# A graph network's last stage: weighted one-hots on two engines, a part of the reciprocals gathered, and a longer ring of rows

## The chip, the cores and the metric

The kernel runs on one core of a Trainium2 chip. The metric is the time of one execution on the device, in microseconds. A core has five engines with a queue of instructions each: TensorE (PE in the profile; its weight loads are PEld), VectorE (DVE), ScalarE (ACT), GpSimd (POOL) and SyncE (SP, which here only issues transfers and passes on semaphores). A row whose engine ends in q (DVEq, SPq) is about the engine's queue: register operations, loads of a value into a register, semaphore instructions and issued transfers.

## The reference

There are 12500 nodes with 128 features and 200000 edges, sorted by their destination. First come three layers of message passing, then a graph attention; each is followed by a layer norm of the input plus the result (or of the previous x plus the attention's result).

```
hi, hj = h[src], h[dst]
e      = leaky_relu(concat(hi, hj) @ w, 0.2) @ a
exp_e  = exp(e)
denom  = segment_sum(exp_e, src)
att    = exp_e / denom[src]
out    = segment_sum(hi * att, dst)
x      = layernorm(x + out)
```

The last stage, which the change is about, computes `att` and `out`.

## The kernel before

The edges are taken 128 at a time as a *row* (a partition for each edge). The nodes are taken 128 at a time as a *window*. A row that has edges of two windows is used twice, so there are T = 1664 *tiles*, each a pair of a row and a window. Sixteen tiles are a turn (104 turns), eight are a half or *group* (208 groups). For a tile, the edges' rows are summed into the window's nodes by one matmul: its weights are a *one-hot* matrix (edge by node of the window, 1 where the edge's destination is that node), and its moving operand is the row. `tile_row` holds the window and the row number of each tile; each engine reads the eight of a group into registers (`load_tiles`, line 376).

In the last stage the one-hot isn't 1 but the edge's attention weight, `exp_e / denom[src]`. One group goes this way:

- **Looking up the reciprocals.** `denom` is summed per source node as a 128 x 98 matrix (node within its chunk by chunk) and inverted (`rden`), then split into three bfloat16 parts (`rden_3`). ScalarE's queue loads the low 7 bits of the source numbers of a group, broadcast over the partitions (`load_lo`, line 824). VectorE compares them with the partition's number (`hot_lo`, lines 1416 to 1421), TensorE multiplies by the three parts (`look_up`, lines 1044 to 1051, 24 matmuls a group), and VectorE picks, from the 98 chunks, the one of the edge's high bits, with a sum (`weights_of`, L1428, eight times a group). Line L1434 multiplies by the exponentials and so makes the eight weights.
- **The weighted one-hots.** GpSimd makes all eight of a group, one `tensor_scalar` each (`weigh_half`, lines 680 to 689, L688): compare the columns' numbers with the edge's node number `rel_now`, and multiply by the weight. Each waits until its buffer `hot[:, j, :]` was used by the group before. ScalarE copies `rel_now` for it (`prepare`, lines 828 to 837).
- **The sums.** TensorE multiplies, two tiles in a PSUM bank (`sum_half`, L1062), with a wait for the bank, for the one-hot and for the row. VectorE adds each result to the node's sum `agg` (`add_tile`, L1226); each add waits until the one before it is complete.
- **The rows.** They come back from DRAM (`x1_of`) in order, through a ring of 16 (`slots` in `rows`, a slot being 257 floats wide of which 128 are used), four at a time. SP issues the loads and declares rows as arrived, half by half (`stream_turn`, lines 564 to 575).

The order of VectorE's work is written out: in a turn of the loop, for both halves, `weights_of` of group g+1, `hot_lo` of g+3, then `add_half` of g. TensorE's is `sum_half` of g, then `look_up` of g+2. SP's, for each half h of the ring:

```
wait x1_in of half h, twice; sem_inc(arrived, QUAD) each
wait rows_used for the last tile that needs half h
load half h of the next turn (two loads)
```

Of the kernel before, what the change touches and what calls it, by code (L numbers as in the profile page):

```python
# [17 lines left out]
P = 128  # L18
D = 128
# [16 lines left out]
LEFT = ROWS - FULL * TPI  # L36
HALVES = 2 * (FULL + 1)
T = -(-(ROWS + WINS - 1) // TPI) * TPI
TURNS = T // TPI
# [18 lines left out]
HI = CHUNKS  # L58
LAYER_A, LAYER_B = LAYERS, LAYERS + 1
assert EP * EC == E and QROWS >= T and PP * PC == QPAD - E  # L60
assert HALF < LEFT < TPI and QROWS == T

# [26 lines left out]
def gnn(nc, x, src, dst, w1, b1, w2, b2, eps, w, a, out):  # L89
    ctx = ExitStack()  # L90
    with ctx:
# [17 lines left out]
        table_p = nc.dram_tensor("table_p", (NPAD, ROW), f32).ap()  # L109
        x1_of = nc.dram_tensor("x1_of", (QROWS, P, D), f32).ap()  # L110


# [43 lines left out]
        weight = big[:, turn_at + TPI:turn_at + 2 * TPI]  # L156
        rel_now = big[:, turn_at + 2 * TPI:turn_at + 3 * TPI]

        src_r = sb("src_r", [P, QROWS], i32)
# [3 lines left out]
        rows = sb("rows", [P, TPI * ROW], f32)  # L163
        slots = rows[:, :].rearrange("p (t f) -> p t f", t=TPI)
        hot = sb("hot", [P, HALF, P], f32)
        idx_now = sb("idx_now", [P, TPI], i32)
# [183 lines left out]
        weight_ready = sem("weight_ready")  # L350
        rel_kept = sem("rel_kept")
        hot_w_ready = sem("hot_w_ready")
        x1_in = sems("x1_in", TPI // QUAD)
        var_ready = sem("var_ready")
# [84 lines left out]
        def _(sp):  # L439
# [116 lines left out]

            def load_quad(q, turn, n):
                sp.dma_start(slots[:, q * QUAD:q * QUAD + n, 0:D],  # L558
                             x1_of[ds(turn * TPI + q * QUAD, n), :, :].rearrange("r e d -> e r d")).then_inc(x1_in[q], 16)

            for q in range(QUADS):
                load_quad(q, 0, QUAD)

            def stream_turn(turn, last):
                for h in range(2):
                    for q in range(2 * h, 2 * h + 2):
                        sp.wait_ge(x1_in[q], 16 * (turn + 1))
                        sp.sem_inc(arrived, QUAD)  # L568
                    need = sp.value_load(need_row[0:1, ds(2 * turn + h, 1)], min_val=HALF, max_val=T)
                    sp.wait_ge(rows_used, USED + LAYER_B * T + need)  # L570
                    stand_alone(sp)
                    for q in range(2 * h, 2 * h + 2):
                        n = QUAD if not last else min(QUAD, LEFT - q * QUAD)
                        if n > 0:
                            load_quad(q, turn + 1, n)

            with sp.Fori(0, FULL - 1) as i:
                stream_turn(i, False)
            stream_turn(FULL - 1, True)
            for q in range(-(-LEFT // QUAD)):  # L580
                sp.wait_ge(x1_in[q], 16 * (FULL + 1))
                sp.sem_inc(arrived, min(QUAD, LEFT - q * QUAD))
            sp.sem_inc(arrived, SPARE)
# [10 lines left out]
        def _(pool):  # L594
# [85 lines left out]
            def weigh_half(turn, h):  # L680

                pool.wait_ge(weight_ready, 2 * turn + h + 1)
                pool.wait_ge(rel_kept, 2 * turn + h + 1)
                for j in range(HALF):
                    t = h * HALF + j
                    pool.wait_ge(rows_used, LAYER_B * T + turn * TPI + t + 1)
                    stand_alone(pool)
                    pool.tensor_scalar(hot[:, j, :], iota_f[:, :], rel_now[:, t:t + 1], weight[:, t:t + 1],  # L688
                                       ALU.is_equal, ALU.mult).then_inc(hot_w_ready, 1)

            with pool.Fori(0, TURNS) as i:
                for h in range(2):
                    weigh_half(i, h)


        @block.scalar
        def _(act):
# [126 lines left out]
            def load_lo(s, group):  # L824
                act.dma_start(lo_row[:, s, :], lo_rows[ds(group * HALF, HALF), :]
                              .rearrange("(o g) e -> o (g e)", o=1).to_broadcast([P, HALF * P])).then_inc(lo_in[s], 16)
# [12 lines left out]
            act.sem_inc(hot_w_ready, 2 * HALF)  # L839
            for s in range(2):  # L840
# [23 lines left out]
        def _(pe):  # L864
# [179 lines left out]
            def look_up(s, group):  # L1044

                pe.wait_ge(lo_hot_ready, 2 * (group + 1))
                for j in range(HALF):
                    to = ps[4 + 2 * s + j // QUAD][:, (j % QUAD) * HI:(j % QUAD + 1) * HI]
                    for k in range(3):
                        ins = pe.matmul(to, lo_hot[:, s, j * P:(j + 1) * P], rden_3[:, k, :], start=(k == 0), stop=(k == 2))  # L1050
                ins.then_inc(looked_up, 1)

            def sum_half(turn, h):
                group = 2 * turn + h
                tiles = load_tiles(group * HALF, PE_E)
                for j in range(HALF):
                    t = group * HALF + j
                    if j % 2 == 0:
                        pe.wait_ge(bank_free, 3 * T + t + 2)
                    pe.wait_ge(hot_w_ready, 2 * HALF + t + 1)  # L1060
                    wait_row(LAYER_B, tiles[j])
                    pe.matmul(ps[j // 2][:, (j % 2) * D:(j % 2 + 1) * D], hot[:, j, :], rows_of(tiles[j], D),  # L1062
                              start=True, stop=True).then_inc(rows_used, 1)

            pe.wait_ge(rden_ready, 1)
            look_up(0, 0)
            look_up(1, 1)
# [11 lines left out]
        def _(dve):  # L1079
# [316 lines left out]

            own.add(dve.tensor_single_scalar(src_t[:, :], src_t[:, :], 7, ALU.logical_shift_right))
            own.wait()
            dve.tensor_copy(hi_t, src_t[:, :]).then_inc(hi_ready, 1)
# [4 lines left out]
            own.wait()  # L1404
            own.add(dve.tensor_copy(rden_3[:, 0, :], rden))
            own.wait()
            for k in range(1, 3):
                own.add(dve.tensor_tensor(rden, rden, rden_3[:, k - 1, :], ALU.subtract))
                own.wait()
                own.add(dve.tensor_copy(rden_3[:, k, :], rden))  # L1410
                own.wait()
            dve.sem_inc(rden_ready, 1)
            dve.wait_ge(hi_ready, 1)
            dve.wait_ge(exp_kept, TURNS + 1)

            def hot_lo(s, group, lap):

                dve.wait_ge(lo_in[s], 16 * (lap + 1))
                for q in range(2):
                    dve.tensor_scalar(lo_hot[:, s, q * QUAD * P:(q + 1) * QUAD * P], lo_row[:, s, q * QUAD * P:(q + 1) * QUAD * P],  # L1420
                                      node_c[:, 0:1], None, ALU.is_equal).then_inc(lo_hot_ready, 1)

            def weights_of(s, group):

                dve.wait_ge(looked_up, group + 1)
                for j in range(HALF):
                    of = ps[4 + 2 * s + j // QUAD][:, (j % QUAD) * HI:(j % QUAD + 1) * HI]
# [16 lines left out]
            hot_lo(1, 1, 0)  # L1444
            weights_of(0, 0)
            hot_lo(0, 2, 1)
            with dve.Fori(0, TURNS - 2) as i:
                own.enter(i, 2)
                for h in range(2):
                    weights_of(1 - h, 2 * i + h + 1)  # L1450
# [3 lines left out]
            weights_of(1, GROUPS - 3)  # L1454
            hot_lo(1, GROUPS - 1, TURNS - 1)
            add_half(TURNS - 2, 0)
            weights_of(0, GROUPS - 2)
            add_half(TURNS - 2, 1)
            weights_of(1, GROUPS - 1)
            add_half(TURNS - 1, 0)  # L1460
# [32 lines left out]
```

## Time and profile before

| | us |
|---|---|
| median of 3 runs | 9913.05 (9911.86 to 9916.32) |
| profiled execution, its own time | 9915.03 |
| its span, first to last instruction | 9913.0 |
| GpSimd busy | 7363.9 (74%) |
| TensorE busy, matmuls | 6765.6 (68%) |
| VectorE busy | 5036.0 (51%) |
| ScalarE busy | 691.1 (7%) |
| mean granted TensorE clock | 0.628 of full |

The profile is of one execution. Busy shares are of the whole span; the three layers fill it to about 6200 us, the scoring of the edges to about 8220, and the last stage reaches to about 9865, followed by the last norm. So a share for the span says little of the last stage. Idle times in the rows stand before an instruction, with what ended them.

### The profile page before, as it was taken

To read this page: it belongs to the slowest core of one execution; us is meant where nothing else is said; L and a number is where in the kernel's file an instruction comes from. 1 tells how busy PE (TensorE), PEld (TensorE's weight loads), DVE (VectorE), ACT (ScalarE), POOL (GpSimd) and SP (SyncE) were. 2 spreads that over 40 slices of the span, in tenths; PEclk is the share of its full clock that TensorE was granted. 3 is DMA by queue.
4 is the path that set the end of the run, shared out by engine and by line. 5 is a ranking of instruction groups with operands and counts; after the bars stand their busy time and mean duration, and the time that the engine had idled before them with its cause. 6 is when DMAs were issued, how large, how long until landed. Compare 5 with 4: busy or idle time off the path is not lost.

```text
span 9913.0 us, 200391 instructions
## 1 busy us (share of the span) xinstructions
PE 6765.6 (68%) x29626; PEld 5121.7 (52%) x29627; DVE 5036.0 (51%) x20694; ACT 691.1 (7%) x1668; POOL 7363.9 (74%) x8006
## 2 busy tenths in 40 slices
PE   4666666666666666666666667777777778777776
PEld 3444444444444444444444445666767776666664
DVE  3333333343333333433333335777777787666666
ACT  0000000010000000000000001222222220000001
POOL 5777777757777777577777775777777777787886
PEclk6555555565555555555555557898898887777777
DMA  3222222222222222222222223666666764333333
GB/s 87 53 53 53 53 53 53 53 69 53 53 53 53 53 53 53 70 53 53 53 53 53 53 53 96 174 182 180 181 181 182 183 182 116 95 97 94 96 96 94
DMA packets 889258, 883.54 MB, mean 89 GB/s; under 512 B 241058, under 2 KB 707128, under 8 KB 889187
## 3 DMA queue, kind: packets, MB, share of 16 engines
q0 software_dynamic: 225904, 515.07, 20.2%
q1 hardware_dynamic: 597889, 251.76, 9.0%
q10 hardware_dynamic: 65426, 116.27, 4.1%
q8 instruction: 15, 0.25, 0.0%
q14 instruction: 24, 0.20, 0.0%
HBM read 743.81 MB, written 137.14 MB: 89 GB/s over the span
## 4 chain that ended last, share of the span: by engine, by line
POOL 53%; issue 24%; PE 12%; DMA 5%; DVE 2%; SPq 2%; POOLq 1%; ACT 1%; DVEq 0%; ACTq 0%
POOL rows L642 52%; PE psum L1062 7%; PE psum L1050 2%; DMA idx_now<-src_r 2%; DMA rows<-table_p,idx_now 2%; POOL hot L688 1%; SPq L558 1%; PE psum L944 1%; DVE agg L1226 1%; DVE big L1428 0%; POOLq L647 0%; ACT work L858 0%; DMA table_g<-work 0%; SPq L491 0%; PE psum L933 0%
## 5 line engine op out<-in xcount | busy, mean ns | idle before, releaser
L933 PE MATMUL psum<-rows,hot 128*128 x9984 | 3734.2, 496 | 2157.8 <-SPq L489 1627.8
L933 PEld LDWEIGHTS psum<-rows,hot 128*128 128x128 f32 x9984 | 2500.8, 311 | 3391.3 <-issue 3351.6
L1226 DVE TENSOR_TENSOR agg<-agg,psum 128x128 f32 x6656 | 1914.8, 288 | 4111.3 <-PE psum L933 3650.0
L642 POOL DMA_INDIRECT rows<-table_g,idx_now x3126 | 2963.6, 948 | 1066.0 <-issue 951.3
L642 POOL DMA_INDIRECT rows<-table_p,idx_now x1563 | 1524.8, 976 | 488.6 <-issue 451.4
L642 POOL DMA_INDIRECT rows<-in_x,idx_now x1563 | 1480.6, 947 | 476.3 <-issue 476.0
L688 POOL TENSOR_SCALAR hot<-iota_f,big 128x128 f32<-128x128 f32 x1664 | 1322.1, 806 | 325.4 <-DVE big L1434 277.4
L1062 PE MATMUL psum<-rows,hot 128*128 x3328 | 915.5, 403 | 365.8 <-SPq L568 251.9
L1035 PE MATMUL psum<-rows,ident 128*128 x3328 | 822.5, 333 | 343.3 <-SPq L489 339.4
L1062 PEld LDWEIGHTS psum<-rows,hot 128*128 128x128 f32 x3328 | 664.9, 250 | 589.1 <-issue 551.0
L1032 PE MATMUL psum<-big,work 128*128 x3328 | 771.5, 318 | 120.9 <-DVE score L1334 84.7
L1215 DVE TENSOR_TENSOR hot<-iota_f,rel_t 128x512 f32<-128x512 f32 x1248 | 853.9, 684 | 0.1
L1035 PEld LDWEIGHTS psum<-rows,ident 128*128 128x128 f32 x3328 | 585.4, 220 | 451.8 <-issue 403.3
L1334 DVE CUSTOM_DVE_ANT_0 work<-work,a,psum 128x128 f32<-128x128 f32 x1664 | 526.4, 353 | 415.5 <-ACT work L809 410.3
L1032 PEld LDWEIGHTS psum<-big,work 128*128 128x128 f32 x3328 | 587.7, 221 | 153.4 <-issue 148.0
L1326 DVE TENSOR_SCALAR work<-iota_f,hilo,exp_now 128x98 f32<-128x98 f32 x1680 | 574.3, 343 | 0.3 <-ACT exp_now L795 0.3
L1017 PE MATMUL psum<-work 128*128 128x98 f32 x3360 | 523.5, 294 | 2.3 <-DVE work L1328 2.2
L1328 DVE TENSOR_SCALAR work<-iota_f,hilo 128x128 f32<-128x128 f32 x1680 | 517.8, 309 | 0.0
L1017 PEld LDWEIGHTS psum<-work 128*128 128x128 f32 x3360 | 489.2, 216 | 4.1 <-DVE work L1328 2.9
L1428 DVE SCALAR_TENSOR_TENSOR big<-iota_f,big,psum 128x98 f32<-128x98 f32 x1664 | 411.7, 313 | 137.8 <-PE psum L1050 125.9
L809 ACT ACTIVATE work<-psum 128x256 f32<-128x256 f32 x832 | 319.7, 384 | 1495.9 <-PE psum L1035 1458.5
L1050 PE MATMUL psum<-big 128*128 128x98 bf16 x4992 | 401.4, 264 | 4.4 <-DVE big L1420 4.4
(147 smaller groups left out, 2345.4 us busy)
## 6 DMA issues: line engine op xcount, KB each, us to landing
x_of<-rows SPq DMA_DIRECT2D x390, 256.0 KB
rows<-x_of SPq DMA_DIRECT2D x390, 256.0 KB, 3.3
work<-rel_rows ACTq DMA_DIRECT2D x208, 256.0 KB
big<-lo_rows ACTq DMA_DIRECT2D x208, 256.0 KB, 3.8
rows<-table_g,idx_now POOLq DMA_INDIRECT x3126
rows<-in_x,idx_now POOLq DMA_INDIRECT x1563
rows<-table_p,idx_now POOLq DMA_INDIRECT x1563
idx_now<-src_r SPq DMA_DIRECT2D x784, 4.0 KB
```

Of the source, the lines that this page charges most:

```text
L642: pool.indirect_dma_start(out=slots[:, j, 0:wide], out_offset=None, in_=table, in_offset=bass.IndirectOffsetOnAxis(ap=idx_now[:, j:j + 1], ...
L688: pool.tensor_scalar(hot[:, j, :], iota_f[:, :], rel_now[:, t:t + 1], weight[:, t:t + 1], ALU.is_equal, ALU.mult).then_inc(hot_w_ready, 1)
L933: pe.matmul(ps[j][:, 0:D], hot[:, j, :], rows_of(tiles[j], D), start=True, stop=True).then_inc(rows_used, 1)
L1017: pe.matmul(den_ps, den_hot[:, t % 8, 1, :], den_hot[:, t % 8, 0, 0:HI], start=False, stop=False).then_inc(den_added, 1)
L1032: pe.matmul(sums, hot_t[:, t // QUAD, (t % QUAD) * P:(t % QUAD + 1) * P], q_rows[:, ds(window_of(tile) * PW, PW)], start=True, stop=False)
L1035: pe.matmul(sums, ident[:, :], rows_of(tile, PW), start=False, stop=True).then_inc(rows_used, 1)
L1050: ins = pe.matmul(to, lo_hot[:, s, j * P:(j + 1) * P], rden_3[:, k, :], start=(k == 0), stop=(k == 2))
L1062: pe.matmul(ps[j // 2][:, (j % 2) * D:(j % 2 + 1) * D], hot[:, j, :], rows_of(tiles[j], D), start=True, stop=True).then_inc(rows_used, 1)
L1215: dve.tensor_tensor(hot[:, q * QUAD:(q + 1) * QUAD, :], iota_f[:, :].rearrange("p (o n) -> p o n", o=1).to_broadcast([P, QUAD, P]), rel_t[ ...
L1226: dve.tensor_tensor(to, to, sums, ALU.add).then_inc(bank_free, 1)
L1326: dve.tensor_scalar(den_hot[:, t % 8, 0, 0:HI], iota_f[:, 0:HI], hilo[:, 0, t:t + 1], exp_now[:, t:t + 1], ALU.is_equal, ALU.mult)
L1334: ins = dve.tensor_tensor_reduce(out=pos[:, j % BANKS, k, :], in0=pos[:, j % BANKS, k, :], in1=a_08[:, :], scale=1.0, scalar=ps[j % BANKS] ...
```

## The change

- Two of each eight reciprocals (tiles 6 and 7 of a group, `FETCHED`) aren't looked up by matmul but gathered from DRAM. `rden` is turned by TensorE (one transpose), copied by VectorE and stored by SP as a table `table_r` of one float a node. GpSimd issues two indirect DMAs a group (`fetch_half`), by indices that VectorE copies to `idx_now`.
- GpSimd makes the one-hots of tiles 1, 4 and 7 as before. ScalarE makes those of 0, 2, 3, 5 and 6 in two steps: `Abs(column - rel)`, then `Relu(weight - weight * that)`, which is the weight where the two are equal and 0 elsewhere, as both are whole numbers. Two scratch tiles `away` take turns.
- VectorE makes `rel_now`, `rel_neg` and `weight_neg` beside the weights.
- The ring of rows has 32 places of 128 floats (`LAP`), and SP declares the next half before it waits for the present one to be used.

```diff
+LAP = 2 * TPI
+LAPS = ROWS // LAP
+LOOKED = (0, 1, 2, 3, 4, 5)
+FETCHED = (6, 7)
+HOT_POOL = (1, 4, 7)
+HOT_ACT = (0, 2, 3, 5, 6)
...
+            sp.wait_ge(rden_taken, 1)
+            sp.dma_start(table_r.rearrange("(h p) o -> h (p o)", p=P), rden_rows).then_inc(rden_out, 16)
...
+            def stream_lap(lap, last):
+                for h in range(LAP // HALF):
+                    if h + 1 < LAP // HALF:
+                        relay_quads(lap, range(2 * h + 2, 2 * h + 4))
+                    else:
+                        relay_quads(lap + 1, range(2))
+                    need = sp.value_load(need_row[0:1, ds(lap * (LAP // HALF) + h, 1)], min_val=HALF, max_val=T)
+                    sp.wait_ge(rows_used, USED + LAYER_B * T + need)
+                    stand_alone(sp)
                     for q in range(2 * h, 2 * h + 2):
...
-                for j in range(HALF):
+                for j in HOT_POOL:
...
+            def fetch_half(group, h):
+                pool.wait_ge(idx_ready, group + 1)
+                stand_alone(pool)
+                for k, j in enumerate(FETCHED):
+                    pool.indirect_dma_start(out=rden_e[:, h * HALF + j:h * HALF + j + 1], out_offset=None, in_=table_r,
+                                            in_offset=bass.IndirectOffsetOnAxis(ap=idx_now[:, h * FETCHES + k:h * FETCHES + k + 1], axis=0)) \
+                        .then_inc(rden_in[h * FETCHES + k], 16)
...
+            with pool.Fori(0, TURNS - 1) as i:
                 for h in range(2):
                     weigh_half(i, h)
+                    fetch_half(2 * i + h + 2, h)
...
             def prepare(turn, h, more):
                 group = 2 * turn + h
+                act.wait_ge(weight_ready, group + 1)
+                def distance(n):
+                    t = h * HALF + HOT_ACT[n]
+                    act.wait_ge(hot_act, len(HOT_ACT) * (group + 2) + max(n - 1, 0))
+                    act.activation(away[:, n % 2, :], iota_f[:, :], ACT.Abs, bias=rel_neg[:, t:t + 1]).then_inc(away_ready, 1)
+                def weigh(n):
+                    j = HOT_ACT[n]
+                    t = h * HALF + j
+                    act.wait_ge(away_ready, len(HOT_ACT) * group + n + 1)
+                    act.wait_ge(rows_used, LAYER_B * T + turn * TPI + t + 1)
+                    act.activation(hot[:, j, :], away[:, n % 2, :], ACT.Relu, bias=weight[:, t:t + 1],
+                                   scale=weight_neg[:, t:t + 1]).then_inc(hot_act, 1)
+                for n in range(len(HOT_ACT)):
+                    distance(n)
+                    if n >= 1:
+                        weigh(n - 1)
+                weigh(len(HOT_ACT) - 1)
                 if more:
                     act.wait_ge(lo_hot_ready, 2 * (group + 1))
                     load_lo(h, group + 2)
-                act.wait_ge(hot_w_ready, HALF * (group + 1))
-                act.activation(rel_now[:, h * HALF:(h + 1) * HALF], rel_t[:, ds(turn * TPI + h * HALF, HALF)],
-                               ACT.Copy).then_inc(rel_kept, 1)
...
+            def weights_of(s, group, lap, more):
                 dve.wait_ge(looked_up, group + 1)
-                for j in range(HALF):
+                for j in LOOKED:
...
                 own.add(ins)
                 own.wait()
-                dve.wait_ge(hot_w_ready, HALF * (group + 1))
-                dve.tensor_tensor(weight[:, s * HALF:(s + 1) * HALF], rden_e[:, s * HALF:(s + 1) * HALF],
-                                  exp_t[:, ds(TPI + group * HALF, HALF)], ALU.mult).then_inc(weight_ready, 1)
+                dve.wait_ge(hot_act, len(HOT_ACT) * (group + 1))
+                dve.wait_ge(hot_pool, len(HOT_POOL) * (group + 1))
+                for k in range(FETCHES):
+                    dve.wait_ge(rden_in[s * FETCHES + k], 16 * (lap + 1))
+                here = slice(s * HALF, (s + 1) * HALF)
+                dve.tensor_copy(rel_now[:, here], rel_t[:, ds(group * HALF, HALF)])
+                dve.tensor_scalar(rel_neg[:, here], rel_t[:, ds(group * HALF, HALF)], -1.0, None, ALU.mult)
+                dve.scalar_tensor_tensor(weight_neg[:, here], rden_e[:, here], -1.0, exp_t[:, ds(TPI + group * HALF, HALF)],
+                                         ALU.mult, ALU.mult)
+                dve.tensor_tensor(weight[:, here], rden_e[:, here], exp_t[:, ds(TPI + group * HALF, HALF)],
+                                  ALU.mult).then_inc(weight_ready, 1)
+                if more:
+                    first = (group + 2) * HALF + LOOKS
+                    dve.tensor_copy(idx_now[:, s * FETCHES:(s + 1) * FETCHES], src_t[:, ds(first, FETCHES)]).then_inc(idx_ready, 1)
```

TensorE's `look_up` runs over `LOOKED` too (18 matmuls a group), `hot_lo` compares 512 and 256 columns instead of 512 twice, and `load_lo` loads six rows instead of eight.

## Rows read from the trace of the kernel before

**Rows 1.** The page, groups of instructions: count, busy, mean ns, idle before.
```profile
L642 POOL DMA_INDIRECT rows<-table_g,idx_now x3126 | 2963.6, 948 | 1066.0 <-issue 951.3
...
L688 POOL TENSOR_SCALAR hot<-iota_f,big 128x128 f32<-128x128 f32 x1664 | 1322.1, 806 | 325.4 <-DVE big L1434 277.4
```
**Rows 2.** Table of windows over the last stage, 8240 to 9864 us: sum.
```profile
sum 1624.00, PE 1258.18 PEld 1024.25 DVE 1041.50 ACT 44.70 POOL 1322.09; mean PE 157.27 PEld 128.03 DVE 130.19 ACT 5.59 POOL 165.26
```
**Rows 3.** Who waited for whom, 8240 to 9864: us, times, longest.
```profile
PE psum L1062 <- SPq L568: 251.9, 154, 1.8
...
DVE big L1428 <- PE psum L1050: 124.2, 136, 1.1
...
PE psum L1062 <- POOL hot L688: 22.4, 35, 2.1
```
**Rows 4.** Single lines, last stage: ns min/median/max, first and last start.
```profile
L1434 DVE TENSOR_TENSOR big<-big,exp_t x208: 168/169/279, 8240.4 to 9856.7; 128x8 f32<-128x8 f32 x104
L1434 DVEq FUSED_REGOPS  x204: 57/57/57, 8243.1 to 9835.2; - x102
...
L378 DVEq TENSOR_LOAD <-tile_row x208: 593/597/611, 8243.5 to 9861.0; - x104
```
**Rows 5.** Timeline of a turn without hand-over waits: start, us, instruction, [idle before].
```profile
8303.00 0.17 DVE L1434 TENSOR_TENSOR big<-big,exp_t 128x8 f32<-128x8 f32 x1 [0.24 <-DVE big L1428]
8303.13 0.61 DVE L1420 TENSOR_SCALAR big<-big,node_c 128x512 bf16<-128x512 int16 x2
...
8303.45 6.36 POOL L688 TENSOR_SCALAR hot<-iota_f,big 128x128 f32<-128x128 f32 x8 [0.97 <-DVE big L1434]
...
8304.24 0.29 DVE L1226 TENSOR_TENSOR agg<-agg,psum 128x128 f32 x1 [0.50 <-PE psum L1062]
...
8307.50 0.29 DVE L1226 TENSOR_TENSOR agg<-agg,psum 128x128 f32 x1 [0.17 <-DVE agg L1226]
8307.72 0.32 DVE L1428 SCALAR_TENSOR_TENSOR big<-iota_f,big,psum 128x98 f32<-128x98 f32 x1
...
8309.94 0.17 DVE L1434 TENSOR_TENSOR big<-big,exp_t 128x8 f32<-128x8 f32 x1 [0.24 <-POOL hot L688]
...
8317.27 0.17 DVE L1434 TENSOR_TENSOR big<-big,exp_t 128x8 f32<-128x8 f32 x1 [0.24 <-DVE big L1428]
```
**Rows 6.** Timeline of a group with the hand-over wait.
```profile
9007.57 0.96 SPq L558 DMA_DIRECT2D rows<-x_of  x2
...
9008.82 0.79 PE L1062 MATMUL psum<-rows,hot 128*128 x2 [1.51 <-SPq L568]
...
9009.41 2.17 PE L1050 MATMUL psum<-big 128*128 128x98 bf16 x24
9011.69 4.21 PE L1062 MATMUL psum<-rows,hot 128*128 x14
```
**Rows 7.** SP's line L558, the loads of rows: issue to landing.
```profile
DMA to landing us min/median/max: 2.9/3.3/7.0
```
**Rows 8.** DMA issues: count, KB each where known, median us to landing.
```profile
big<-edge_dst,row_i POOLq DMA_INDIRECT x13, 2.5
```
**Rows 9.** ScalarE's groups over the span: count, busy, mean ns, idle before.
```profile
L795 ACT ACT_TABLE_LOAD x103 | 132.1, 1283 | 2.6 <-issue 0.7
...
L858 ACT ACTIVATE work<-agg,shift,rstd 128x128 f32<-128x128 f32 x98 | 40.3, 494 | 0.0
...
L735 ACT ACTIVATE w<-psum 128x128 f32<-128x128 f32 x2 | 0.5, 260 | 0.0
```
**Rows 10.** Timeline at the end of the scoring stage, small operations.
```profile
8219.20 0.17 DVE L1367 TENSOR_SCALAR hilo_i<-src_t 128x16 int32<-128x16 int32 x1
...
8219.28 0.17 DVE L1368 TENSOR_SCALAR hilo_i<-src_t 128x16 int32<-128x16 int32 x1
```
**Rows 11.** Timeline at the stage's start, while GpSimd runs without a break.
```profile
8243.35 0.90 DVE L1420 TENSOR_SCALAR big<-big,node_c 128x512 bf16<-128x512 int16 x2
```
**Rows 12.** Timeline of the preparation of the reciprocals.
```profile
8233.11 0.77 DVE L1403 RECIPROCAL big<-big 128x98 f32<-128x98 f32 x1
```

More of the change, by code:

```diff
@@ L59 @@
 LAYER_A, LAYER_B = LAYERS, LAYERS + 1
+LOOKED = (0, 1, 2, 3, 4, 5)
+FETCHED = (6, 7)
+HOT_POOL = (1, 4, 7)
+HOT_ACT = (0, 2, 3, 5, 6)
+LOOKS = len(LOOKED)
+FETCHES = len(FETCHED)
+assert LOOKED + FETCHED == tuple(range(HALF))
 assert EP * EC == E and QROWS >= T and PP * PC == QPAD - E
@@ L555, in _, with load_quad, relay_quads @@
             sp.wait_ge(rows_used, USED + LAYER_B * T)
[L557 to L561, printed above, removed]
+            def load_quad(q, lap, n):
+                sp.dma_start(lap_rows[:, q * QUAD:q * QUAD + n, :],
+                             x1_of[ds(lap * LAP + q * QUAD, n), :, :].rearrange("r e d -> e r d")).then_inc(x1_in[q], 16)
+            for q in range(LAP // QUAD):
                 load_quad(q, 0, QUAD)
[L564 to L569, printed above, removed]
+            sp.wait_ge(rden_taken, 1)
+            sp.dma_start(table_r.rearrange("(h p) o -> h (p o)", p=P), rden_rows).then_inc(rden_out, 16)
+            def relay_quads(lap, quads):
+                for q in quads:
+                    sp.wait_ge(x1_in[q], 16 * (lap + 1))
+                    sp.sem_inc(arrived, QUAD)
+            def stream_lap(lap, last):
[5 more added lines that the diff above has]
+                    need = sp.value_load(need_row[0:1, ds(lap * (LAP // HALF) + h, 1)], min_val=HALF, max_val=T)
                     sp.wait_ge(rows_used, USED + LAYER_B * T + need)
@@ L572, in stream_turn @@
                     for q in range(2 * h, 2 * h + 2):
-                        n = QUAD if not last else min(QUAD, LEFT - q * QUAD)
+                        n = QUAD if not last else min(QUAD, LAP_LEFT - q * QUAD)
                         if n > 0:
[L575 to L582, printed above, removed]
+                            load_quad(q, lap + 1, n)
+            relay_quads(0, range(2))
+            with sp.Fori(0, LAPS - 1) as i:
+                stream_lap(i, False)
+            stream_lap(LAPS - 1, True)
+            assert LAP_LEFT > HALF
+            for q in range(2, -(-LAP_LEFT // QUAD)):
+                sp.wait_ge(x1_in[q], 16 * (LAPS + 1))
+                sp.sem_inc(arrived, min(QUAD, LAP_LEFT - q * QUAD))
             sp.sem_inc(arrived, SPARE)
@@ L1059, in sum_half @@
                         pe.wait_ge(bank_free, 3 * T + t + 2)
-                    pe.wait_ge(hot_w_ready, 2 * HALF + t + 1)
+                    if j in HOT_ACT:
+                        pe.wait_ge(hot_act, len(HOT_ACT) * (group + 2) + HOT_ACT.index(j) + 1)
+                    else:
+                        pe.wait_ge(hot_pool, len(HOT_POOL) * (group + 2) + HOT_POOL.index(j) + 1)
                     wait_row(LAYER_B, tiles[j])
-                    pe.matmul(ps[j // 2][:, (j % 2) * D:(j % 2 + 1) * D], hot[:, j, :], rows_of(tiles[j], D),
+                    pe.matmul(ps[j // 2][:, (j % 2) * D:(j % 2 + 1) * D], hot[:, j, :], rows[:, ds((tiles[j] & (LAP - 1)) * D, D)],
                               start=True, stop=True).then_inc(rows_used, 1)
+            pe.wait_ge(rden_whole, 1)
+            pe.transpose(ps[3][0:HI, 0:P], rden, ident[:, :]).then_inc(rden_flipped, 1)
             pe.wait_ge(rden_ready, 1)
+            pe.wait_ge(rden_taken, 1)
             look_up(0, 0)
@@ L1395, in _ @@
             dve.wait_ge(rows_used, USED + LAYER_B * T)
-            own.add(dve.tensor_single_scalar(src_t[:, :], src_t[:, :], 7, ALU.logical_shift_right))
+            own.add(dve.tensor_single_scalar(hi_t.bitcast(i32), src_t[:, :], 7, ALU.logical_shift_right))
             own.wait()
-            dve.tensor_copy(hi_t, src_t[:, :]).then_inc(hi_ready, 1)
+            dve.tensor_copy(hi_t, hi_t.bitcast(i32)).then_inc(hi_ready, 1)
+            for h in range(2):
+                dve.tensor_copy(idx_now[:, h * FETCHES:(h + 1) * FETCHES],
+                                src_t[:, h * HALF + LOOKS:(h + 1) * HALF]).then_inc(idx_ready, 1)
             dve.wait_ge(den_added, 8 + T + TPI + 1)
@@ L1418, in hot_lo @@
                 dve.wait_ge(lo_in[s], 16 * (lap + 1))
[L1419 to L1423, printed above, removed]
+                for e0, e1 in ((0, QUAD * P), (QUAD * P, LOOKS * P)):
+                    dve.tensor_scalar(lo_hot[:, s, e0:e1], lo_row[:, s, e0:e1], node_c[:, 0:1], None,
+                                      ALU.is_equal).then_inc(lo_hot_ready, 1)
+            def weights_of(s, group, lap, more):
                 dve.wait_ge(looked_up, group + 1)
-                for j in range(HALF):
+                for j in LOOKED:
                     of = ps[4 + 2 * s + j // QUAD][:, (j % QUAD) * HI:(j % QUAD + 1) * HI]
```

57 lines of the change are left out of this document (41 added, 16 removed).

## The prediction, made before the result was known

> **What bounds the kernel now.** I read the page first. GpSimd looks like the fullest engine over the whole span, but its busy share mixes stages: lines L642 and L688 never run at the same time [rows 1]. So the second view is the stretch of the last stage alone, 8240 to 9864 us, by the table of windows: GpSimd 1322 of 1624 us, TensorE 1258, VectorE 1042 and ScalarE only 45 [rows 2]. The reader is to see that GpSimd is busy four fifths of the stage and ScalarE hardly at all. That would make the split look worth a lot, so the third view asks what the engines wait for. TensorE waits 252 us for SP's line L568 (a row declared as arrived), VectorE's look-ups wait 124 us for TensorE's, and TensorE waits for GpSimd's one-hots only 22 us [rows 3]; GpSimd itself waits 277 us for VectorE's line L1434, the weights [rows 1]. So GpSimd's work isn't what TensorE waits for; GpSimd itself is kept waiting by VectorE, and TensorE by SP.
>
> The unit of the stage is a group of 8 tiles; there are 208. L1434 runs once a group, 208 times from 8240.4 to 9856.7 [rows 4], so a group takes (9856.7 - 8240.4) / 207 = 7.81 us. The fourth view, the timeline, tells what a group takes when nothing is late. From L1434 at 8303.00 over 8309.94 to 8317.27 a turn of two groups takes 14.27 us, 6.94 and 7.33 [rows 5]. VectorE doesn't rest in it beyond its own gaps: eight look-ups 0.24 apart ((8309.94 - 8307.72 - 0.32 - 0.24) / 7), the weights, two compares L1420, a gap of 0.50, eight adds 0.47 apart ((8307.50 - 8304.24) / 7), and the next look-up starts with no wait for anybody. The whole stage fits this: of its 207 intervals none but the very first is under 6.89 us, 36 lie at 6.89 to 6.97 and 46 between 7.3 and 7.45. I take **14.27 / 2 = 7.14 us as VectorE's floor**. GpSimd has 6.35 us of work in such a group and TensorE two idle pieces.
>
> The other intervals, up to 9.6 us, are longer by a hand-over. SP frees a half of the ring, issues two loads (0.96 us at 9007.57) and only then declares the other half, though its rows landed long ago. TensorE stands 1.51 us for that at 9008.82, and its look-ups of the group, 2.17 us from 9009.41, are late by as much [rows 6]; these are what VectorE waits for. So the stage has 208 x (7.81 - 7.14) = **140 us above VectorE's floor**, and the rest is VectorE's.
>
> **The change part by part.**
>
> *Ring of 32.* SP now declares the next half before it waits for the present one to be used. TensorE has a whole half (8 rows) declared ahead, and a load has three halves, some 21 us, to land where it took 3.3 us (median), 7.0 at most [rows 7]. I take all 140 us as removed except a tenth of each group's ripple: 0.03 us a group, 6 us (my choice; nothing in the floor turns shows more). If TensorE stays late for another reason, the gain shrinks up to the whole 140.
>
> *Split of the one-hots.* GpSimd's part falls from eight of 0.79 us to three, 2.4 us, and gains two indirect DMAs at 0.95 + 0.34 us each (1066.0 / 3126 of idle time before one) [rows 1], 2.6 us: about 5.4 us a group with its 0.45 us of waking, under 7.3. ScalarE gets five Abs and five Relu. Nearest rows: a 128x128 ACTIVATE with two per-partition operands 0.494 us, one after another 0.41 apart; with none 0.26 [rows 9]. So Relu 0.49, and Abs with its one operand midway, 0.38; the gap of 0.49 - 0.41 between length and spacing makes 0.30 from an Abs to what follows. By the two scratch tiles an Abs waits for the Relu two before it, so a pair costs about 0.30 + 0.49 + 0.1 of hand-over = 0.89, and five pairs about 4.5 us, with its issue of a load 4.9; from below 10 x 0.26 = 2.6, from above ten in series at 0.49 + 0.1 = 6. All are under 7.14, so the split is worth nothing by itself here: it is hidden behind VectorE. It matters in one place: the first one-hot is there about 1.2 us after the weights (it was 0.45 + 0.8), and TensorE can't use it sooner than VectorE's adds have freed the first bank, L1434 + 2.1 us [rows 5]. TensorE then needs 8 x 0.60 us for the tiles (4.21 us for 14 matmuls, two a tile) and 18/24 of 2.17 us for the look-ups, 1.63, with 0.3 between [rows 6]: 6.7 to 6.8 us in the slow groups around 9010. It fits, with half a microsecond over.
>
> *VectorE, the bound.* Removed: two of eight look-ups, 2 x 0.238 = **-0.48 us**. The narrower second compare takes its columns off the engine, but VectorE's adds start when the TENSOR_LOAD of the tile numbers is back (0.597 us, begun at 8303.3 while the compares run) [rows 4, 5]: worth nothing. Added, on VectorE's queue behind `own.wait()`: three more waits, and three small operations before the weights plus the copy of indices behind them. A wait in the loop costs at least a register operation like L1434's, 57 ns [rows 4]; I take 0.08 each, **+0.24**. A small operation without a wait starts 0.08 after the one before it in the scoring stage; L1434 to L1420, with register operations between, 0.13 [rows 5, 10]. All four index by the group, so I take 0.11 each, **+0.44**. Net +0.20 us a group, 42 us. From below: waits free, 0.08 for each operation, net -0.16. From above: each operation runs out in full (0.17 + 0.04), waits 0.1, and the copies meet GpSimd at the shared port, 0.3 in all: +0.84 + 0.3 + 0.3 - 0.48 = +0.96. The operations have no waits between them, so the value near the lower end is the nearer one.
>
> Do they meet GpSimd? While GpSimd ran without a break, the two compares of L1420 took 0.90 us instead of 0.61 [rows 5, 11]. GpSimd finishes its fetches about 5.9 us after the weights and the small operations come at 6.7 to 7.3, so they meet rarely; a meeting costs 0.1 to 0.3 us. The Trainium skill (SBUF — State Buffer, Who interferes with whom) has it that a VectorE copy or tensor_scalar in a two-port mode and a GpSimd instruction exclude each other for a whole instruction. By that rule a meeting would cost up to one whole one-hot, 0.79 us, and one in each group would bring the sum to 9824 + 164 = 9988; 0.90 against 0.61 shows less than half of that.
>
> *Gathered reciprocals.* The indices for group g+2 are written at the end of the weights of g, the gather is issued after GpSimd's three one-hots of g, 3.1 us after the weights, both are out by 5.6, and with 2.5 us of return (the gathers of whole edge rows) land at 8.1 [rows 8]. They are needed two groups on, at about 14.4. Hidden, with 6 us of cover; without it, each microsecond late costs 208 us.
>
> *One-off.* The reciprocals have to be turned, stored and gathered before the first weights. Before, the reciprocal was made at 8233.1 and the first weights came at 8240.4 [rows 4, 12]. After: store at about 8235.6, landed 8238, two gathers issued by 8240.5, landed 8243: +3 us. At the end the last adds are VectorE's in both.
>
> **Sum**, against the profiled execution's 9915.0 us (span 9913.0): -140 + 42 + 6 + 3 = -89, 9826. The median of the runs shown is 2.0 lower, so **9824 us**. In the stage: 7.14 + 0.20 + 0.03 = 7.37 us a group instead of 7.81.
>
> **Rivals.**
> - *VectorE's additions are nearly free.* For: they start 0.08 apart where nothing waits. Then the floor is 6.98 us, the sum -140 - 33 + 9 = -164, 9749. Against: TensorE wants 6.8 at the lower clock and would hold it a little, 9760.
> - *Part of the stalls stays*, because TensorE's slack of half a microsecond is used up in the slow groups: 0.2 us more a group, 42 us, 9866; with 0.4 it is no change. For: a tile took 0.60 us there. Against: the floor turns come back all through the stage.
> - *Slower: VectorE's own work outgrows the stalls.* The place is the run from the last look-up to the first add. Its additions would have to cost over 0.67 + 0.48 = 1.15 us a group, where I count 0.68. At the upper bound the floor is 8.10: -140 + 200 + 9, 9982. For: VectorE is the only engine without slack, so each of its new instructions counts 208 times. Against: 0.08 spacing.
> - *ScalarE reloads its tables.* A load takes 1.283 us, and the exponentials' loop has one in each turn [rows 9]. One a turn is hidden (4.9 x 2 + 1.3 = 11.1 of 14.7). One for every activation would make 10 x 1.283 + 4.9 = 17.7 us a group, 9.9 more than now: 208 x 9.9 = +2060, 11970. It decides from about two loads a group. The Trainium skill (ScalarE: Activation LUTs, Table sets: the hidden batching unit) says that relu and abs are in every set, so no reload would come between them; no Abs runs in this trace.
> - *No change:* the hand-over isn't the reason for the slow groups. Against: 154 waits end on it [rows 3].
>
> **Chances.** The forecast 0.60 (its own range 9785 to 9860); nearly free additions 0.12; part of the stalls 0.11; within 0.2% 0.07 (0.2% is about what a measurement of this kernel tells from no change); slower 0.10, of it 0.02 table loads. Faster: 0.83. The range leaves out about 2 in 10: 9750 to 9890, from nearly free additions to 0.3 us of stalls beyond mine.
>
> **What would show it.** Right: L1434 every 7.3 to 7.5 us, no wait on the line of the arrivals, VectorE with no waits on others in the stage, GpSimd under 5.6 us busy a group, ScalarE near 4. Wrong: look-ups or adds of VectorE waiting on TensorE; the weights waiting on a DMA; ACT_TABLE_LOAD many times over; more than 0.7 us added between the last look-up and the first add.

## The result, and the profile after

| | before | after |
|---|---|---|
| median, us | 9911.66 (8 runs) | 11150.32 (11148.02 to 11156.46, 8 runs) |
| ratio to before | | 1.1249, 95% interval 1.1237 to 1.1262 |
| span of the profiled execution, us | 9913.0 | 11147.7 |

The change makes the kernel 12.5% slower, 1239 us, where 88 us faster was forecast; the time is far outside the range. All of it is in the last stage. The weights of a group, line L1524 in the changed kernel, answer to L1434 in [rows 4]:

```profile
L1524 DVE TENSOR_TENSOR big<-big,exp_t x208: 155/161/164, 8238.3 to 11091.6; 128x8 f32<-128x8 f32 x104
```

(11091.6 - 8238.3) / 207 = 13.78 us a group, where it was 7.81 and 7.37 were forecast. The start of the stage isn't later, 8238.3 against 8240.4, and what follows the last weights is as long, 11147.7 - 11091.6 = 56.1 us against 56.3.

The table of who waited for whom over the stage (8240 to 11100; total us, times, longest) has ScalarE's wait for the weights and TensorE's for VectorE's adds among its longest lines. They are echoes: each engine waits about once a group for the one that was held. Only one long line has a transfer as its releaser:

```profile
ACT big L888 <- DVE big L1524: 2042.6, 207, 10.7
...
PE psum L1135 <- DVE agg L1302: 1642.4, 208, 10.4
DVE big L1502 <- DMA big<-lo_rows: 1359.7, 206, 7.3
```

1359.7 / 206 = 6.60 us: VectorE stands once in every group at L1502, the compare of the low bits, until a load has landed. In [rows 3] no such line was among the waits. 13.78 - 6.60 = 7.18 us remain, close to the floor of 7.14 us that the prediction read, and under the 7.37 that it forecast. The timeline of one group tells how the 6.60 come about (start, us, instruction, idle before):

```profile
9505.80 0.16 DVE L1524 TENSOR_TENSOR big<-big,exp_t 128x8 f32<-128x8 f32 x1
9505.92 0.17 DVE L1528 COPY idx_now<-src_t 128x2 int32 x1
...
9506.08 0.70 ACT L888 ACTIVATE big<-iota_f,big 128x128 f32<-128x128 f32 x2 [9.55 <-DVE big L1524]
...
9507.19 0.40 ACT L888 ACTIVATE big<-iota_f,big 128x128 f32<-128x128 f32 x1
...
9508.01 0.40 ACT L888 ACTIVATE big<-iota_f,big 128x128 f32<-128x128 f32 x1
...
9509.13 0.86 ACT L896 ACTIVATE hot<-big 128x128 f32<-128x128 f32 x2
9509.57 0.34 ACTq L876 DMA_DIRECT2D big<-lo_rows  x1
...
9512.65 0.55 DVE L1502 TENSOR_SCALAR big<-big,node_c 128x512 bf16<-128x512 int16 x2 [6.57 <-DMA big<-lo_rows]
9513.70 0.29 DVE L1302 TENSOR_TENSOR agg<-agg,psum 128x128 f32 x1 [0.50 <-issue]
...
9515.04 4.72 PE L1135 MATMUL psum<-rows,hot 128*128 x16 [7.35 <-DVE agg L1302]
```

VectorE makes the weights of group g+1 at 9505.80. ScalarE waited for just these; it makes its five one-hots from 9506.08 on, and only then issues the load of the low bits of group g+3, at 9509.57. A load of this line lands 3.0 us after its issue (the median of L876), and the compare starts 3.08 us after it. VectorE's next instruction after the weights and the indices is the compare of exactly these bits, so it waits for nearly all of ScalarE's work and for the landing, and its eight adds, which free TensorE's banks, stand behind it. Before, ScalarE ran ahead and issued its load here:

```profile
8303.92 0.40 ACTq L825 DMA_DIRECT2D big<-lo_rows  x1
```

That is as soon as the two compares from 8303.13 on in [rows 5] had freed the place, and the load was read two groups on. Now ScalarE is tied to the weights of its group and has lost that lead.

TensorE's mean granted clock is lower too, 0.60 over 8250 to 9600 where it was 0.73 (1 is 2.4 GHz, and 0.5 the lower level of 1.2). That isn't what made the group longer: TensorE itself stands idle for 7.35 us at 9515.04, until an add has freed its bank.

### The profile page after: what moved, and what is told of

It reads as the page before. It is cut to its first block, busy times and chain, and to the rows that moved or that the text cites. A ratio compares the mean times of both kernels' runs of the same rounds, so it can differ in the third digit from the quotient of the medians.

```text
span 11147.7 us, 200134 instructions
## 1 busy us (share of the span) xinstructions
PE 6738.2 (60%) x28379; PEld 5205.4 (47%) x28380; DVE 4998.2 (45%) x20695; ACT 1440.0 (13%) x3540; POOL 6942.2 (62%) x7382
## 4 chain that ended last, share of the span: by engine, by line
POOL 46%; issue 25%; DMA 11%; DVE 8%; ACT 4%; DVEq 3%; PE 1%; ACTq 1%; POOLq 0%; SPq 0%
POOL rows L679 46%; DMA big<-lo_rows 6%; DVE agg L1302 4%; ACT hot L896 3%; DMA idx_now<-src_r 2%; DVE big L1510 2%; DMA rows<-table_p,idx_now 2%; DVEq L1302 1%; DVEq L405 1%; ACT big L888 1%; PE psum L1014 0%; POOLq L684 0%; DMA table_g<-work 0%; ACT work L928 0%; ACTq L887 0%
## 5 line engine op out<-in xcount | busy, mean ns | idle before, releaser
L1003 PE MATMUL psum<-rows,hot 128*128 x9984 | 3735.1, 496 | 2153.9 <-SPq L516 1621.1
L1003 PEld LDWEIGHTS psum<-rows,hot 128*128 128x128 f32 x9984 | 2501.4, 311 | 3387.8 <-issue 3350.2
L1135 PE MATMUL psum<-rows,hot 128*128 x3328 | 971.2, 478 | 1647.2 <-DVE agg L1302 1642.4
L1135 PEld LDWEIGHTS psum<-rows,hot 128*128 128x128 f32 x3328 | 823.4, 307 | 1774.8 <-issue 1686.1
L724 POOL TENSOR_SCALAR hot<-iota_f,big 128x128 f32<-128x128 f32 x624 | 490.4, 790 | 1859.1 <-DVE big L1524 1102.6
L1105 PEld LDWEIGHTS psum<-rows,ident 128*128 128x128 f32 x3328 | 607.9, 228 | 443.8 <-issue 404.6
L1502 DVE TENSOR_SCALAR big<-big,node_c 128x512 bf16<-128x512 int16 (+1 forms) x416 | 114.1, 317 | 1359.7 <-DMA big<-lo_rows 1359.7
L888 ACT ACTIVATE big<-iota_f,big 128x128 f32<-128x128 f32 x1040 | 395.9, 400 | 2081.5 <-DVE big L1524 2061.0
L805 ACT ACTIVATE work<-psum 128x512 f32<-128x512 f32 (+1 forms) x50 | 29.1, 583 | 3973.5 <-PE psum L459 3973.5
```

What stands on the lines that cost most here:

```text
L888: act.activation(away[:, n % 2, :], iota_f[:, :], ACT.Abs, bias=rel_neg[:, t:t + 1]).then_inc(away_ready, 1)
L1003: pe.matmul(ps[j][:, 0:D], hot[:, j, :], rows_of(tiles[j], D), start=True, stop=True).then_inc(rows_used, 1)
L1105: pe.matmul(sums, ident[:, :], rows_of(tile, PW), start=False, stop=True).then_inc(rows_used, 1)
```

## The experiments

Theory A: the loss is this load, queued behind ScalarE's activations. Theory B: the split itself sets the group (a slower maker of one-hots, more handing over between engines), and the load is only where the wait shows. The intervals are of the ratio to the kernel before, which was measured anew beside each set of runs (9917.61, 9912.11 and 9907.31 us).

**The load first.** Line numbers are those of the changed kernel.

```diff
             def prepare(turn, h, more):
                 group = 2 * turn + h
+                if more:
+                    act.wait_ge(lo_hot_ready, 2 * (group + 1))
+                    load_lo(h, group + 2)
                 act.wait_ge(weight_ready, group + 1)
...
                 weigh(len(HOT_ACT) - 1)
-                if more:
-                    act.wait_ge(lo_hot_ready, 2 * (group + 1))
-                    load_lo(h, group + 2)
```

> The changed kernel, with ScalarE's load of the low bits for group g+2 issued before its wait for the weights of group g, instead of behind its ten activations. Theory A (the changed kernel is slow because VectorE's compare waits for a load that stands behind ScalarE's activations; 1359.7 us of such waits in its profile): the wait is gone, the group falls from 13.78 to about 7.2 us (13.78 - 6.60), and the time to 11150 - 1360 = about 9790 us, faster than the kernel before. Theory B (the handing of tiles between the slower ScalarE, TensorE and VectorE sets the group, and the wait for the load is only where it shows): the wait moves to another line, and the time stays above 10900 us.

Measured: 9827.81 us (9824.04 to 9830.71), 0.991 of before, interval 0.9893 to 0.9926. The split, the gathers and the ring are all still in it, so 1322 us go with the place of the load. The group takes (9765.8 - 8240.2) / 207 = 7.37 us (the weights' line):

```profile
L1524 DVE TENSOR_TENSOR big<-big,exp_t x208: 159/161/165, 8240.2 to 9765.8; 128x8 f32<-128x8 f32 x104
```

and the wait of the compare L1502 is nearly gone (us, times):

```profile
  DMA big<-lo_rows: 31.5, 46
```

Theory B falls. The gain was 38 us less than theory A said, 31.5 of which are these remaining waits: the load still stands behind the activations of the group before. One such load is issued at 8441.13, and the compare at 8444.90 has waited 0.61 us for it.

**The load second,** behind the wait for the weights and before the activations.

```diff
                 act.wait_ge(weight_ready, group + 1)
+                if more:
+                    act.wait_ge(lo_hot_ready, 2 * (group + 1))
+                    load_lo(h, group + 2)
```

> The changed kernel, with the same load issued behind ScalarE's wait for the weights, but before the ten activations. Theory A: what remains of the wait is the issue and landing of the load, 0.34 + 3.0 us less the 0.3 us that VectorE needs to come to the compare, so about 3.1 us a group instead of 6.6: 11150 - 208 x 3.5 = about 10420 us. Theory B: no change, above 10900 us. A theory C (it is the activations' own time, not their place before the load): as B.

Measured: 10516.85 us, 1.0603 of before (1.0582 to 1.0625). From who waited for whom (8240 to 11100):

```profile
DVE big L1502 <- DMA big<-lo_rows: 726.5, 206, 4.5
```

That is 3.5 us each where 3.1 were expected, which makes 88 of the 97 us too many. Theory C falls too: the activations are as long as before, and 634 us are gone. With the same work in the same engines, moving one load gives three times: 9828, 10517 and 11150 us, for waits of 0.15, 3.5 and 6.6 us a group.

**The same fault put into the kernel before.** ScalarE does no one-hots here.

```diff
                 if more:
+                    act.wait_ge(weight_ready, group + 1)
                     act.wait_ge(lo_hot_ready, 2 * (group + 1))
                     load_lo(h, group + 2)
```

> The kernel before, with one wait added: ScalarE issues its load of the low bits only when the weights of its group are there. Nothing else of the change is in it. Theory A: VectorE's compare waits about 3.3 us a group for the load to be issued and to land (3.8 us median there), the group is VectorE's floor 7.14 + 3.5 = 10.6 us instead of 7.81, the time about 9912 + 208 x 2.8 = 10500 us. Theory B: GpSimd's one-hots were what limited the group, a load that comes 3 us late is hidden: under 9990 us.

Measured: 10563.82 us, 1.0651 of before (1.0629 to 1.0672). From who waited for whom (8240 to 11100):

```profile
DVE big L1421 <- DMA big<-lo_rows: 789.9, 206, 5.0
```

That is 3.83 us each. One wait for the weights ahead of a load costs this kernel 646 us, 3.1 a group. This is less than 3.83 by what the slow groups had above the floor, 7.81 - 7.14 = 0.67: TensorE still waits 256.4 us for SP, but now while VectorE stands for the load. Theory A is shown from both sides: the fault taken out of the changed kernel, and put into the kernel before.

**The ring alone,** in the kernel before: the longer ring and `stream_lap` of the change, nothing else of it.

```diff
+LAP = 2 * TPI
...
-            def stream_turn(turn, last):
+            def stream_lap(lap, last):
...
-hot[:, j, :], rows_of(tiles[j], D),
+hot[:, j, :], rows[:, ds((tiles[j] & (LAP - 1)) * D, D)],
```

> The kernel before, with the ring of 32 rows and the earlier declaring of the next half alone. By the prediction's first step the 140 us above VectorE's floor go: the group falls from 7.81 to 7.14 to 7.2 us, the time to about 9780 us (9770 to 9800). Rival: GpSimd with its 6.35 us and 0.5 to 1 us of waiting for the weights becomes the bound or the slow groups have another cause: then 9850 us or more, with waits of TensorE for GpSimd's one-hots in place of those for SP.

Measured: 9777.85 us (9776.95 to 9779.69), 0.9859 (0.9842 to 0.9875): 140 us less. The line of the weights:

```profile
L1446 DVE TENSOR_TENSOR big<-big,exp_t x208: 168/169/170, 8242.0 to 9719.4; 128x8 f32<-128x8 f32 x104
```

Who waited for whom in the stage (8240 to 9730), TensorE's wait for SP, which was 251.9 us in [rows 3]:

```profile
PE psum L1074 <- SPq L571: 7.8, 25, 0.8
```

(9719.4 - 8242.0) / 207 = 7.14 us, the floor read from [rows 5]. Of the intervals between two weights 122 were over 7.55 us before, and one is left, the second of the stage. So the handing over by SP was the cause of the slow groups. The run has both parts of it, the 32 places and the earlier declaring; which of them it takes wasn't tried.

**The load two groups further ahead.** It stays behind the activations.

```diff
                 if more:
-                    act.wait_ge(lo_hot_ready, 2 * (group + 1))
-                    load_lo(h, group + 2)
+                    act.wait_ge(lo_hot_ready, 2 * (group + 3))
+                    load_lo(h, group + 4)
...
             for s in range(2):
                 load_lo(s, s)
+            for s in range(2):
+                act.wait_ge(lo_hot_ready, 2 * (s + 1))
+                load_lo(s, s + 2)
```

> The changed kernel, with ScalarE's load still behind the ten activations, but for the group four on instead of two on (two more loads before the loop). Theory A: what counts is not where in ScalarE's queue the load stands but that it is issued after VectorE's last chance to hide it. Issued two groups earlier, it lands some 7 us before its compare; the 31.5 us of waits for this load that the version with the load first still shows go too: 9828 - 31 = about 9797 us. If ScalarE's queue order itself cost something, it would be above 9830 us.

Measured: 9790.02 us (9788.6 to 9791.07), 0.9876 (0.9861 to 0.9891). No wait for this load is left. The group is (9731.8 - 8238.5) / 207 = 7.21 us. So a place behind ScalarE's work is harmless where the load has two groups more to land; it was the pairing of the late place and the next use.

**VectorE's small operations moved to ScalarE,** on top of the load two groups further ahead.

```diff
-                dve.wait_ge(hot_act, len(HOT_ACT) * (group + 1))
-                dve.wait_ge(hot_pool, len(HOT_POOL) * (group + 1))
-                for k in range(FETCHES):
-                    dve.wait_ge(rden_in[s * FETCHES + k], 16 * (lap + 1))
+                dve.wait_ge(rden_in[s], 16 * FETCHES * (lap + 1))
-                dve.tensor_copy(rel_now[:, here], rel_t[:, ds(group * HALF, HALF)])
-                dve.tensor_scalar(rel_neg[:, here], ...
-                dve.scalar_tensor_tensor(weight_neg[:, here], ...
...
+                act.activation(rel_neg[:, here], rel_t[:, ds(group * HALF, HALF)], ACT.Copy, scale=-1.0)
+                act.activation(rel_now[:, here], rel_t[:, ds(group * HALF, HALF)], ACT.Copy)
                 act.wait_ge(weight_ready, group + 1)
+                act.activation(weight_neg[:, here], weight[:, here], ACT.Copy, scale=-1.0)
```

> As the version with the load two groups further ahead, and VectorE keeps only the weights and the indices of its small operations: ScalarE copies the node numbers and negates them and the weights, VectorE's two waits for the one-hots go (its adds order them already) and the two gathers of a half share one semaphore. If VectorE is the bound as the prediction's floor has it, three operations at 0.09 and three waits at 0.07 less are 0.4 to 0.5 us a group: 9797 - 208 x 0.4 = about 9715 us, or 9740 where TensorE with its 6.7 to 6.8 us at the lower clock holds it. Rival: TensorE or the handing of tiles is the bound already: within 15 us of 9797.

Measured: 9707.1 us (9705.92 to 9707.89), 0.9793 (0.9779 to 0.9806). The group is (9648.1 - 8239.8) / 207 = 6.80 us, 0.41 less. Two stretches of the timeline from the last look-up to the weights, first with the operations on VectorE, then without:

```profile
9008.56 0.31 DVE L1514 SCALAR_TENSOR_TENSOR big<-iota_f,big,psum 128x98 f32<-128x98 f32 x1
9009.37 0.17 DVE L1524 COPY big<-rel_t 128x8 f32 x1 [0.48 <-DVE big L1514]
9009.44 0.17 DVE L1525 TENSOR_SCALAR big<-rel_t 128x8 f32 x1
9009.54 0.17 DVE L1526 SCALAR_TENSOR_TENSOR big<-big,exp_t 128x8 f32<-128x8 f32 x1
9009.62 0.16 DVE L1528 TENSOR_TENSOR big<-big,exp_t 128x8 f32<-128x8 f32 x1
```

```profile
9007.28 0.31 DVE L1526 SCALAR_TENSOR_TENSOR big<-iota_f,big,psum 128x98 f32<-128x98 f32 x1
9007.85 0.17 DVE L1533 TENSOR_TENSOR big<-big,exp_t 128x8 f32<-128x8 f32 x1 [0.25 <-DVE big L1526]
```

Three waits are 0.48 - 0.25 = 0.23 us, three operations 9009.62 - 9009.37 = 0.25 us. Of these 0.48 us the group gives back 0.41; most of the rest returns between the weights and the first add, 1.39 us on average where it was 1.34. VectorE is the bound: over the stage TensorE waits 202.3 us for its adds, 205 times, so TensorE doesn't hold it at 6.80.

**No gather:** all eight looked up, on top of the load two groups further ahead.

```diff
-LOOKED = (0, 1, 2, 3, 4, 5)
-FETCHED = (6, 7)
+LOOKED = (0, 1, 2, 3, 4, 5, 6, 7)
+FETCHED = ()
```

> As the version with the load two groups further ahead, but all eight reciprocals looked up by matmul and none gathered (the table is still stored, unused). VectorE does two look-ups more (2 x 0.238), and two waits (0.14) and the copy of indices (0.1) less: +0.24 us a group, 50 us: about 9845 us. If TensorE with 24 instead of 18 look-up matmuls (0.55 us more, 7.3 us at the lower clock) becomes the bound, 9850 to 9880 us. If the gather costs as much as it saves, 9797 us.

Measured: 9836.47 us (9830.33 to 9841.15), 46 us above the version with the gather. The group is (9772.4 - 8233.8) / 207 = 7.43 us (the weights' line, L1520 there), 0.22 more where 0.24 were counted for the gather of two. The ring alone, where GpSimd makes all eight one-hots, takes 9778: the split with VectorE's operations for it costs 59 us as long as nothing is gathered.

**No split:** GpSimd makes all eight, and gathers; the load is two groups further ahead.

```diff
-HOT_POOL = (1, 4, 7)
-HOT_ACT = (0, 2, 3, 5, 6)
+HOT_POOL = (0, 1, 2, 3, 4, 5, 6, 7)
+HOT_ACT = ()
```

> As the version with the load two groups further ahead, but GpSimd makes all eight one-hots and ScalarE none; the two gathers stay. GpSimd then has 8 x 0.79 + 2 x 1.29 = 8.9 us a group and 0.3 us of waking: the group 9.2 us against about 7.2, 9797 + 208 x 2.0 = about 10210 us. If GpSimd's issue of a gather overlaps its computing, it is under 9950 us.

Measured: 10129.76 us, 1.0219 of before (1.0201 to 1.0238), 340 above the version with the split. GpSimd is now busy nearly all the time (its instructions from 8300 to 9600; 147 groups, 8.84 us each where 9.2 were expected, so 80 us less in all):

```profile
L724 POOL TENSOR_SCALAR hot<-iota_f,big 128x128 f32<-128x128 f32 x1174 | 936.4, 805 | 5.3
L732 POOL DMA_INDIRECT big<-table_r,idx_now x294 | 290.5, 988 | 69.2 <-PE psum L1133 44.9 <-issue 24.3
```

So the split costs a little while all is looked up; it makes the room in which the gathers fit.

**Three gathered,** on top of the small operations moved.

```diff
-LOOKED = (0, 1, 2, 3, 4, 5)
-FETCHED = (6, 7)
+LOOKED = (0, 1, 2, 3, 4)
+FETCHED = (5, 6, 7)
```

> As the version with the small operations off VectorE, but three of eight reciprocals gathered and five looked up. VectorE does one look-up less (0.24 us a group), TensorE three matmuls less (0.2 to 0.3 us), GpSimd issues one indirect DMA more (1.29 us): 3 x 0.79 + 3 x 1.29 = 6.2 us and 0.5 of waking and waiting, 6.7 against a group of 6.8. If VectorE is still the bound: 9707 - 50 = about 9657 us. If GpSimd, which takes its last one-hot only after TensorE has used the buffer, and then issues three gathers, becomes the bound: 9700 us or more.

Measured: 9664.26 us (9660.8 to 9668.53), 0.9755 (0.9742 to 0.9768), the fastest here: 43 us less than with two, and 1486 less than the change as it was made. The group is (9605.3 - 8233.6) / 207 = 6.63 us, 0.17 less where a whole look-up is 0.24. That is 36 us; 6 of the 43 are an earlier start of the stage (8233.6 against 8239.8), as the scoring was over earlier (its last splitting of source numbers starts at 8210.7 against 8217.5), which this edit doesn't touch. Which engine keeps the rest of the look-up wasn't tried.

## Why the prediction was wrong, point by point

- **The step that failed** is the one on the split of the one-hots: "with its issue of a load 4.9 ... All are under 7.14, so the split is worth nothing by itself here: it is hidden behind VectorE". It added the load to ScalarE's sum as 0.4 us of occupancy and compared the sum with the group. It didn't ask what the load waits behind now, and who waits for the load. The diff shows it: `load_lo` stood at the head of `prepare`, ahead of any wait on the weights, and stands behind `wait_ge(weight_ready, group + 1)` and ten activations after. VectorE's next step after setting these weights is `hot_lo` of g+3, which needs that load. Worked out from what the prediction had, it gives 0.3 + 4.5 + 0.4 us and the 3.3 of [rows 7] for a landing, 8.5 us from the weights to the compare. Measured were 9512.65 - 9505.80 = 6.85: the activations took less, and the load was issued while the last two still ran. Of these, VectorE stood 6.60 us a group, 1359.7 us in all, a term that the sum didn't have. No rival had it either: the slower ones, with a chance of 0.10, were about VectorE's instructions and table loads.
- *ScalarE's own cost:* the pairs are 0.82 us apart (9507.19 to 9508.01) where 0.89 were taken, Abs 0.400 and Relu 0.478 us where 0.38 and 0.49 were; from first Abs to last Relu 3.9 us where 4.5 were.
- *Table loads:* none came between them; the counts of the whole span, against [rows 9]:

```profile
L896 ACT ACTIVATE hot<-big 128x128 f32<-128x128 f32 x1040 | 477.4, 478 | 0.0
L888 ACT ACTIVATE big<-iota_f,big 128x128 f32<-128x128 f32 x1040 | 395.9, 400 | 2081.5 <-DVE big L1524 2061.0
...
L846 ACT ACT_TABLE_LOAD x103 | 132.1, 1283 | 2.6 <-issue 0.7
```

The 103 loads are those of the scoring, as before. The Trainium skill (ScalarE: Activation LUTs, Table sets: the hidden batching unit) says that abs and relu are in every set; the trace agrees, with 1040 of each and not one load more.
- *What bounds the stage:* right, once nobody waits for the load. The floor of 7.14 us was met exactly by the ring alone, and taking 0.48 us of small operations and waits off VectorE gave 83 us.
- *The ring:* right, 140 us forecast and 140 measured.
- *VectorE's additions:* +0.20 us net was forecast. The ring alone is at 7.14 and the version with the load far ahead at 7.21: +0.07. The look-ups give back 0.48, three waits cost 0.23 (forecast 0.24), three operations 0.25 and the indices 0.12 (9505.80 to 9505.92; forecast 0.44 together). These make +0.12; where the other 0.05 went isn't shown. So the additions cost less than forecast in the operations, not in the waits.
- *Meetings at the shared port:* none in the changed kernel, where the weights took 0.155 to 0.164 us in all 208 groups and GpSimd had stopped by then. Its price can be read where GpSimd makes all eight: 0.19 us in the median and 0.41 at most, where the prediction has 0.1 to 0.3 and, as the upper case, a whole one-hot, 0.79 (the rows are in the last section).
- *The gathers:* right that they are hidden; VectorE's waits on them are one at the start, 2.3 us. GpSimd was through with them 9510.12 + 0.94 - 9505.80 = 5.26 us after the weights, where the prediction says 5.4, 5.6 and 5.9 in different places.
- *One-off:* from the last splitting of source numbers in the scoring to the first weights it was 21.1 us before (8219.3 to 8240.4) and is 22.6 (8215.7 to 8238.3), so +1.5 us where 3 were forecast.
- *The sum:* 9824 was forecast. With the load first the kernel takes 9828, but that it comes so near is luck: 31.5 us of waits for the load are in it. With the load far ahead it takes 9790, 34 less than forecast. VectorE's additions account for some 27 of these, the ripple for 6 and the one-off for 1 or 2. A single order of a queue that was overlooked was worth 1322 with the load first, 1360 with it far ahead.
- *What the parts are worth:* the ring alone takes 9778 us, 7.14 a group; ring, split and gathers together, without the late load, take 9790, 7.21 a group. So the split and the gathers gained nothing as they were made; what this version has over the kernel before is the ring's. They pay (9707, then 9664) only once their small operations are off VectorE, the bound.

## What to carry to other kernels

When work is put into an engine's queue, look at each transfer that the queue issues, not only at the engine's load: what is ahead of the issue now, when its data is first read, and whether the reader is the one that releases what is ahead. Here ScalarE waited for VectorE's weights and VectorE, in its next step, for a load behind that wait, and so two engines that were to overlap took turns. In this profile the root was the wait whose releaser was a DMA; the totals of like size beside it, one of them larger, once a group on TensorE and ScalarE, were its echoes and shrank with it. And work moved off an engine that isn't the bound is worth what it takes off the bound less what it adds there.

## What wasn't expected of the hardware

A gather of 128 single floats costs GpSimd as much as one of whole rows: 0.952 us median, against 0.948 on average for 512 bytes each in [rows 1], and lands in 3.0 us:

```profile
L732 POOL DMA_INDIRECT big<-table_r,idx_now x416: 940/952/1036, 8234.2 to 11076.1; - x139
...
DMA to landing us min/median/max: 2.2/3.0/3.9
```

The landing of the low bits differs with the version, though the load is the same: 3.0 us median in the changed kernel and 3.3 with the load second, both of 192 KB; 3.8 in the kernel before and 3.4 with the fault put into it, both of 256 KB. With the load second it is issued 0.14 us after VectorE has fallen idle, which with the landing makes about the 3.5 us of waiting. Why the landings differ wasn't tried.

VectorE's small operations take longer beside a GpSimd that runs without a break. The negated weights, in the changed kernel and in the version without the split (ns min/median/max):

```profile
L1522 DVE SCALAR_TENSOR_TENSOR big<-big,exp_t x208: 156/169/171, 8238.2 to 11091.5; 128x8 f32<-128x8 f32 x104
```

```profile
L1519 DVE SCALAR_TENSOR_TENSOR big<-big,exp_t x208: 155/354/585, 8234.5 to 10064.6; 128x8 f32<-128x8 f32 x104
```

That is 0.19 us more in the median and 0.41 at most. GpSimd's own one-hots take 0.805 us on average there, so none of the 208 meetings cost a whole one.
